# Four V tiles built side by side from alternating loads, and the last head's reciprocals moved, in a transformer layer

### What does this kernel compute?

```python
# x: [4, 2048, 2048] f32, 16 heads of 128
h = layernorm(x)
q, k, v = split_heads(h @ Wq), split_heads(h @ Wk), split_heads(h @ Wv)
scores = (q @ k.T) * tril(ones)              # masked scores are 0, not -inf
out = softmax(scores / sqrt(2048)) @ v
x = x + out @ Wo
h = layernorm(x)
xq = quantize_rows(h)                        # s = 127/max|row|, round(h*s)/s
x1, x3 = split(xq @ w13.T)                   # hidden 5632 each
g = rmsnorm(square(relu(x1)) * x3) * norm_w
return x + quantize_rows(g) @ w2.T
```

### Which lines change?

In the first stage the loads of rows and of the pieces of Wv are issued in turn, and the first four V tiles are worked piece by piece in four PSUM banks, as rows and pieces arrive. Two of the stretches of keep_running go (18 and 12 matmuls). Tiles of this stage use four PSUM banks instead of two, the transposes of the next block are placed five matmuls before the end of the work on the present one, a V tile waits for each half of its block, and VectorE copies a block's transposes after the small operations of the next block (shift_scale) instead of before them. The first scores wait until the stage's last tile is evacuated. At the end of the attention, VectorE's four reciprocals of the last head leave the steps: the first half's stand around the sums behind them, the second half's between the additions of the output projection; TensorE works one more output tile before the last sums.

```diff
--- before.py
+++ after.py
@@ -41,10 +41,12 @@
 
 
 
-PRE = []
-for _b in range(NB):
-    PRE.append([("V", 0, _b)])
-    PRE[_b] += {3: [("K", 0, 0), ("Q", 0, 0)], 7: [("Q", 0, 1)], 11: [("K", 0, 2)]}.get(_b, [])
+
+SIDE = 4
+PRE = [[], [], [("V", 0, _b) for _b in range(SIDE)], [("V", 0, SIDE)], [("K", 0, 0), ("Q", 0, 0)]]
+for _b in range(SIDE + 1, NB):
+    PRE.append([("V", 0, _b)] + {7: [("Q", 0, 1)], 11: [("K", 0, 2)]}.get(_b, []))
+NPRE = sum(len(_seg) for _seg in PRE)
 UNITS = {"V": 16, "K": 16, "Q": 16, "S": 14, "O": 15}
 FILL = NS - 1
 MAIN = []
@@ -78,6 +80,11 @@
 
 def last_cleared(kind, a):
     return CLEARED[TILES[last_index(kind, a)]]
+
+
+def pj_bank(n):
+
+    return n % (4 if n < NPRE else 2)
 
 
 def wo_bank(n):
@@ -387,12 +394,13 @@
 
         g.dma_start(identb[:], id_d[:]).then_inc(d_constb, 16)
         load_x(1)
-        for q in range(3):
-            load_wv0(q)
         load_x(2)
+        load_wv0(0)
+        load_x(3)
+        load_wv0(1)
+        load_wv0(2)
+        load_x(4)
         load_wv0(3)
-        load_x(3)
-        load_x(4)
         g.dma_start(wqk[0][:], wqk_d[0]).then_inc(d_wqk[0], 16)
         for b in range(5, NB):
             load_x(b)
@@ -512,17 +520,17 @@
         def project(n):
 
             kind, a, b = TILES[n]
-            pb = n % 2
-            if n >= 2:
+            pb = pj_bank(n)
+            if n >= NPRE:
                 t.wait_ge(a_pj, CLEARED[TILES[n - 2]])
+            elif n >= 4:
+                t.wait_ge(a_pj, CLEARED[TILES[n - 4]])
             if kind == "V":
                 if a > 0:
                     t.wait_ge(d_wv, 16 * a)
-                else:
-                    t.wait_ge(v_ev, 2 * b + 2)
                 for c in range(DC):
-                    if (a, b, c) == (0, 0, 12):
-                        keep_running(18)
+                    if a == 0 and c % 8 == 0:
+                        t.wait_ge(v_ev, 2 * b + 1 + c // 8)
                     if a == 0 and c % 4 == 0:
                         t.wait_ge(d_wv0[c // 4], 16)
                     ins = t.matmul(bank(pb), lnx[:, c * T + b * 128:c * T + b * 128 + 128],
@@ -600,15 +608,31 @@
         keep_running(40)
         transposes1(0)
         keep_running(18)
-        n = 0
-        for b in range(NB):
-            if b == 1:
-                keep_running(12)
-            if b + 1 < NB:
-                transposes1(b + 1)
-            for _ in PRE[b]:
+        transposes1(1)
+
+        first = [project(b) for b in range(SIDE)]
+
+        def piece(*blocks):
+            for b in blocks:
+                for _ in range(4):
+                    next(first[b])
+
+        piece(0, 1)
+        transposes1(2)
+        piece(0, 1, 2, 2)
+        transposes1(3)
+        piece(0, 1, 2, 3, 3, 3)
+        piece(0, 1, 2, 3)
+        transposes1(SIDE)
+        n = SIDE
+        for b in range(SIDE, NB):
+            segment = PRE[b] if b > SIDE else PRE[SIDE - 1] + PRE[SIDE]
+            units = sum(UNITS[x[0]] for x in segment)
+            for x in segment:
                 for _u in project(n):
-                    pass
+                    units -= 1
+                    if units == 5 and b + 1 < NB:
+                        transposes1(b + 1)
                 n += 1
 
         def fill_stream(first):
@@ -634,6 +658,7 @@
             t.matmul(bank(b0 + 1, w), kf[h % 2][:, TQ + i * 128:TQ + i * 128 + 128],
                      qf[h % 2][:, lo:hi], start=True, stop=True).then_inc(p_s, 1)
 
+        t.wait_ge(a_pj, NPRE)
         scores(0, 0)
         for h in range(H):
             hh, vb = h % 4, vt[(h // 4) % 2]
@@ -697,8 +722,8 @@
                 ins.then_inc(p_wo, 1)
 
         output(2, 0, DC - 1)
+        output(3, 0, DC - 1)
         sums(H - 1, 1)
-        output(3, 0, DC - 1)
         for n, (tc, e) in enumerate(WO):
             output(n, DC - 1 if n < 4 else 0, DC)
             if tc >= 2 and n + 1 == WO_DONE[tc]:
@@ -910,6 +935,8 @@
             return v.scalar_tensor_tensor(nmr[i], mv[i][:, 0:1], -1.0, rstd[i], op0=MUL, op1=MUL)
 
         for b in range(NB):
+            if b in (SIDE, SIDE + 1):
+                evac_t1(b - 1)
             if b >= 2:
                 v.wait_ge(a_xh, b - 1)
             if b == 0:
@@ -917,10 +944,10 @@
             else:
                 v.wait_ge(d_x[b % 8], 16 * (b // 8 + (b % 8 > 0)))
                 moments(xin[b % 8], b % 2, lambda e: None).then_inc(v_stat, 1)
-            if b >= 1:
-                evac_t1(b - 1)
             v.wait_ge(a_sd, b + 1)
             shift_scale(b % 2).then_inc(v_rs, 1)
+            if b >= 1 and b not in (SIDE, SIDE + 1):
+                evac_t1(b - 1)
         evac_t1(NB - 1)
         v.wait_ge(d_const, 48)
         v.tensor_tensor(nw2[:], nw[:], nw[:], op=MUL)
@@ -1003,18 +1030,17 @@
                     head_out(h - 1, 1)
                 elif k == 4:
                     head_pv(h, 0)
-                elif k == 8:
+                elif k == 8 and h < H - 1:
                     head_recip(h, 0, 0)
-                elif k == 10:
+                elif k == 10 and h < H - 1:
                     head_recip(h, 0, 1)
                 elif k == 11:
                     if h == H - 1:
-                        head_out(h, 0)
+                        head_recip(h, 0, 0)
                     high_low(h)
         head_pv(H - 1, 1)
-        head_recip(H - 1, 1, 0)
-        head_recip(H - 1, 1, 1)
-        head_out(H - 1, 1)
+        head_recip(H - 1, 0, 1)
+        head_out(H - 1, 0)
 
         def evac_t2(tc):
             xq3 = xqfm[:, (tc // 4) * 8192:(tc // 4) * 8192 + 8192].rearrange("p (c w) -> p c w", w=512)
@@ -1053,6 +1079,11 @@
             v.wait_ge(d_xr[tc % 3], 16 * (tc // 3 + 1))
             v.tensor_tensor(x1[:, e * 512:e * 512 + 512], bank(wo_bank(n)),
                             x1[:, e * 512:e * 512 + 512], op=ADD).then_inc(v_wo, 1)
+
+            if n in (2, 4):
+                head_recip(H - 1, 1, n // 2 - 1)
+            elif n == 5:
+                head_out(H - 1, 1)
             if n - 1 in WO_SCALE:
                 round_row(WO_SCALE.index(n - 1))
             if n in WO_SCALE:
```

### What did one profiled run look like?

One profiled execution on the slowest core, in us unless ns is written; L12 is line 12 of the kernel. 1 busy time (PEld: TensorE's weight loads), 2 busy tenths in 40 slices (PEclk: granted clock), 3 DMA queues, 4 the chain that ended last, 5 costly groups with the idle time before them and its releaser, 6 DMA issues.

```text
span 1791.5 us, 26220 instructions; the slowest of 8 cores (1790.3 to 1791.5 us)
## 1 busy us (share of the span) xinstructions
PE 1771.1 (99%) x8844; PEld 827.2 (46%) x8844; DVE 800.7 (45%) x1273; ACT 401.1 (22%) x596; POOL 440.7 (25%) x483
## 2 busy tenths in 40 slices
PE   8999999999999999999999999999999999999999
PEld 4454444444444444444444444444444444444444
DVE  4734444444444467778722222222232358771001
ACT  3543333333333334321211111111111110000000
POOL 2023444344434446500022222222222211000000
PEclk9999999999999999999999999999999999999999
DMA  9831115111411144583364444575444528589321
GB/s 232 244 51 24 29 30 79 24 28 25 72 24 25 24 77 89 101 206 142 89 100 71 74 82 81 85 121 84 82 71 71 82 46 132 148 138 161 93 79 47
DMA packets 27200, 155.03 MB, mean 87 GB/s; under 512 B 3264, under 2 KB 3520, under 8 KB 12480
## 3 DMA queue, kind: packets, MB, share of 16 engines
q0 software_dynamic: 14832, 118.53, 38.6%
q1 hardware_dynamic: 12096, 34.30, 5.8%
q10 hardware_dynamic: 144, 0.52, 0.1%
HBM read 239.36 MB, written 16.78 MB: 143 GB/s over the span
## 4 chain that ended last, share of the span: by engine, by line
PE 93%; DVE 2%; DMA 1%; ACT 1%; DVEq 1%; issue 1%; POOL 0%; ACTq 0%; POOLq 0%
PE PS L738 33%; PE PS L537 19%; PE PS L773 17%; PE PS L528 10%; PE PS L694 5%; PE PS L663 3%; PE PS L632 2%; PE PS L634 2%; DMA xin<-xt 1%; ACT xhat L815 1%; PE PS L595 1%; PE PS L577 0%; PE PS L679 0%; PE PS L578 0%; DVEq L909 0%
## 5 line engine op out<-in xcount | busy, mean ns | idle before, releaser
L738 PE MATMUL PS<-xqfm,slab 128*128 128x512 bf16 x2816 | 608.9, 379 | 0.9 <-DVE xqfm L1024 0.9
L738 PEld LDWEIGHTS PS<-xqfm,slab 128*128 128x128 bf16 x2816 | 275.3, 98 | 332.6 <-issue 2.0
L537 PE MATMUL PS<-lnx,wqk 128*128 128x512 bf16 x1536 | 352.6, 379 | 1.2 <-ACT vt L795 1.2
L773 PE MATMUL PS<-w2s,arena 128*128 128x512 bf16 x1408 | 304.6, 379 | 0.2 <-DVE sbc L1130 0.2
L1083 DVE TENSOR_TENSOR ut<-PS,rt 128x512 f32<-128x512 f32 x88 | 60.8, 691 | 409.5 <-PE PS L738 409.5
L528 PE MATMUL PS<-wv_sb,lnx 128*128 128x512 bf16 x1024 | 235.0, 379 | 1.8 <-DMA wv_sb<-wv 1.8
L537 PEld LDWEIGHTS PS<-lnx,wqk 128*128 128x128 bf16 x1536 | 149.3, 98 | 172.4 <-issue 1.7
L478 POOL TENSOR_TENSOR sqacc<-sqacc,sq 128x512 f32<-128x512 f32 x86 | 108.3, 1259 | 464.5 <-ACT sq L857 464.5
L773 PEld LDWEIGHTS PS<-w2s,arena 128*128 128x128 bf16 x1408 | 137.8, 98 | 166.7 <-issue 1.4
L418 POOL TENSOR_TENSOR csum<-csum,eb 128x512 f32<-128x512 f32 (+3 forms) x112 | 120.9, 1080 | 234.0 <-ACT eb L836 232.5
L836 ACT ACTIVATE eb<-PS 128x1024 bf16<-128x1024 f32 x192 | 154.5, 807 | 51.4 <-DVE PS L986 44.4
(11 more groups left out here) (118 smaller groups left out, 1215.4 us busy)
## 6 DMA issues: line engine op xcount, KB each, us to landing
slab<-w POOLq DMA_DIRECT2D x44, 1024.0 KB, 9.4
w2s<-w POOLq DMA_DIRECT2D x16, 1408.0 KB, 20.4
wqk<-wqk POOLq DMA_DIRECT2D x16, 1024.0 KB, 10.4
xin<-xt POOLq DMA_DIRECT2D x15, 1024.0 KB, 25.8
wo<-wo POOLq DMA_DIRECT2D x4, 2048.0 KB, 15.7
x1s<-xt SPq DMA_DIRECT2D x8, 1024.0 KB, 5.5
x1sp<-x1s SPq DMA_DIRECT2D x8, 1024.0 KB, 4.1
ot<-x1sp SPq DMA_DIRECT2D x32, 256.0 KB, 7.6
```

What stands on the lines that cost most here:

```text
L537: ins = t.matmul(bank(pb), wqk[a % 2][:, w0 + c * 128:w0 + c * 128 + 128], lnx[:, c * T + b * 512:c * T + b * 512 + 512], start=(c == 0), ...
L738: ins = t.matmul(bank(b0 + x), slab[fb % 4][:, x * D + c * 128:x * D + c * 128 + 128], xqfm[:, hf * 8192 + c * 512:hf * 8192 + c * 512 + 512],
L773: ins = t.matmul(bank(b), arena[:, f * TQ + hf * 512 + j * 128:f * TQ + hf * 512 + j * 128 + 128], w2s[slot][:, (f % 11) * 512:(f % 11) * ...
```

### What were the times without the change?

| | |
|---|---|
| time, median of 3 runs | 1792.5 us (1792.34 to 1792.58) |
| the profiled execution's own time | 1793.26 us |
| span of its slowest core | 1791.5 us (all cores 1790.3 to 1791.5) |
| busy: TensorE matmul / VectorE / ScalarE / GpSimd | 1771.1 / 800.7 / 401.1 / 440.7 us |
| chain that ended last | TensorE 93%, VectorE 2%, DMA 1%, ScalarE 1% |
| first scores of the first head | 117.20 us after the span's start |

### What happened to the run time?

The edit saved 0.51% of the run time.

The changed kernel takes 1783.7 us (median; 1783.4 to 1784.1), before 1792.5 us. The ratio is 0.9949 with a 95% interval of [0.9937, 0.9961]: 8.8 us saved, 0.5%. All times here are medians of the executions in which neither die of the chip ran at a lower clock.

The account below looks back on a forecast made before the run. The prediction took TensorE to set the end, so the gain is its idle and filler time removed: 5.2 us in the first stage plus 4.1 net at the last head, 9.3 saved, giving 1783.2 us, range 1779.5 to 1787.5.

Parts of the forecast that it names:

- The first stage's step: First stage: with loads in turn and four tiles side by side, scores start at 112 instead of 117.2 us; 5.2 saved.
- all three of its terms: Last head: 2.3 us saved at its last steps, 2.8 behind them, 1.0 returned at the feed-forward's start; net 4.1.
- Behind the steps: Last head after its last steps: 7.7 us of TensorE work plus 0.8 waiting instead of 11.3 us; 2.8 saved.
- the granted clock of 0.85 there: Last head behind its steps: the 11.3 us before included a wait of 1.28 and a granted clock of 0.85.
- The feared clock loss: First stage's last 54 us: without fillers, TensorE at its lower level for a quarter, costs 13, ends 1797; slower 0.03.

### Why was the prediction right?

- **The outcome and its main cause.** 1783.2 us was forecast and 1783.7 measured, 8.8 less than before. The main cause is the first stage: the new order of loads brings the third and fourth block of rows early (VectorE starts on them at 17.35 and 22.20 instead of 25.57 and 31.27 us), and four V tiles side by side use each row block and each piece of Wv as it lands, so that the sixth block's V tile starts at 53.60 instead of 61.10 us and the first scores at 111.65 instead of 117.20. With the first stage's change alone the kernel took 1786.7 us (about 6 saved); the rest, about 3, is the last head. The total lies 0.5 us from the forecast, in part by luck: on the slowest core the first stage gave 0.35 more than forecast, the last head 1.1 less.
- **Load order and tile order only together.** With the loads in turn but V tiles one after the other the kernel took 1798.2 us, 0.28% slower than before; with tiles side by side and the old loads it took 1791.4 us with the last head's gain in it, and the first scores came at 118.4, later than before. Fitting the orders of TensorE and VectorE to the old loads did not help (1792.2 us). So with the old loads none of the side-by-side orders tried made the slowest core faster in the first stage; whether another would is open. None of them had the two stretches of fillers (matmuls on constants that keep TensorE busy) back in place, so how much of their loss is the late rows and how much the fallen clock is not separated. The rest of the first stage's change (four PSUM banks, where the transposes stand, waits for half blocks) was not put back by itself either.
- **The first stage's step.** The prediction said: the sixth block still lands at 44.7, five V tiles, K and Q are done by 51 to 53, VectorE then paces the blocks at 4.9 us, the last V tile ends at 111, and the evacuation costs 0.9. Measured: 44.55; 52.9; 4.84; 110.7; 0.94. The lead is made in the first 54 us and only held afterwards. 5.2 was forecast, 5.55 measured on the slowest core.
- **VectorE's new order of copies** is no part of the paced stretch's gain: with the old order V tiles came every 4.80 us, with the new one every 4.84, and the kernel took 1784.8 us, not to be told from 1783.7 by the intervals of their ratios. What it frees on TensorE it takes back by letting VectorE stand (0.49 us a block) while ScalarE works the square root.
- **The tail was mis-sized in all three of its terms.** Forecast: 2.3 saved at the last head's last two steps (TensorE's waits of 1.90 and 0.40 us, put down to the reciprocals, go), 2.8 behind them, less 1.0 given back at the feed-forward's start, net 4.1. Measured: 1.40, 2.17 and 0.53, net 3.0. At the steps a wait of 0.84 stays, because the last mask stands behind a column sum of 0.99 us on VectorE. The same column sum takes 0.56 us in the other 15 heads and in the kernel before; GpSimd is busy for 0.85 of the 0.99 us here and idle in the other cases, but that this is the reason is not shown.
- **Behind the steps** the prediction reckoned 7.7 us of TensorE's own work and 0.8 of waiting; it took 8.9 (747.23 to 756.17), since what is left of VectorE's chain still sets the next start: 8.4 us from its first reciprocal to the end of the first addition (1.76 reciprocal, 2.0 for the sums' parts, 0.7, 1.76 reciprocal, 0.7 product, a wait of 0.7 for four matmuls, 0.7 addition). The prediction also listed the granted clock of 0.85 there as part of the loss. It was not: in a run of the old tail, with only the loads reordered, the same 15 matmuls went at full clock (3.40 instead of 5.08 us); TensorE then waited 1.88 instead of 0.19 us for VectorE, and the fifth output tile came at the same distance (12.26 and 12.27 us).
- **In the tail TensorE's new order gains nothing without the reciprocals' move.** With the four reciprocals put back and TensorE's new order kept, the kernel took 1791.5 us, 4.8 more than with the old tail entire: the last two wait for sums that now come later, TensorE waits 4.52 us, and its clock falls to 0.78. The reciprocals' move with TensorE's old order was not run. A reciprocal of 256 columns takes 1.76 us, a product of 512 columns 0.69, five times the time per column. The Trainium skill, on its page VectorE: DVE Perf Modes, section "First, the fixed hardware budget", says that a reciprocal runs as an iterative divide with a repeat count of 8 in the pipe. The ratio goes the same way; the page gives no time to set beside it.
- **The feared clock loss** (fillers gone, waits bring TensorE to its lower level, 1797 us) did not come: over 13 to 55 us the granted clock of the changed kernel is 1.00 on the slowest core, with waits of at most 1.01 us there, and 0.96 on two of the eight cores, which end among the first. But it was near. In every run with the old loads and without those fillers the waits grew to 2.6 us and more, the clock fell (0.74 over 28 to 47 us in one), and 16 matmuls took up to 6.51 instead of 3.61 us. With the new loads, the fillers and V tiles one after the other it fell too (0.92 over 13 to 55 us on the slowest core). New loads and tiles side by side together thus also do what the fillers did.

### What carries over to other kernels?

When operands arrive in pieces through one queue, order the queue so that every arrival opens work, and keep as many accumulators open as that needs; either half alone made the first stage slower here. Where the bottleneck waits for a chain of operations on another engine, take slow ones (here reciprocals) off that chain and place them where the engine has idle time, and do not count the bottleneck's own low clock as a loss while it waits for that chain anyway. Fillers may go only when the waits that they filled go too.

### What did the runs show of the hardware?

- TensorE's clock fell behind waits of about 1 us and more, but not behind all of them. With waits of 2.02 and 0.40 us around one set of transposes the next 16 matmuls took 5.30 us, against 3.61 at the full 2.4 GHz; with 3.64, 1.33 and 2.59 us within 14 us the granted clock was 0.74 over 28 to 47 us, so the engine spent about half of it at the lower level, 1.2 GHz. In the changed kernel it stayed at 1.00 on the slowest core (waits of 0.48 to 1.01 us), and was 0.79 over 20 to 28 us on two others (waits of up to 1.15 and 1.39 us there). The same waits of 1.90 and 0.40 us at the last head's end were followed by 15 matmuls in 5.08 us in the kernel before and in 3.40 us with the new loads alone. The Trainium skill, on its page TensorE: Matmul & The Clock Gate, section "What's actually happening", puts it so: "the default state is throttled, and activity releases the throttle"; these rows agree.
- The same loads landed at different times on different cores, and the order of work decided how much of that reached the end. With the old loads and fitted orders VectorE could start on the third block of rows at 24.76 us on the fastest core and at 27.89 on the slowest; the sixth block's V tile started at 58.67 and 64.21, and the spans were 1787.0 to 1792.5 us. In the kernel before the third block's start lay between 24.88 and 26.45 us and the spans between 1790.3 and 1791.5; with the whole change the spans were 1780.4 to 1782.2.
